# Scan states of the odd directions kept in PSUM, a later place for the product with C, and a PSUM accumulator for the depthwise taps

## The edit

In the scan, the recurrence of an odd direction writes its states over the exponentials in dA (PSUM) and no longer over g. ScalarE turns them back from there, and does so for both odd directions before it writes the next exponentials into that buffer. GpSimd may refill a g buffer of an odd direction when its recurrence is done, no longer when it was turned back. The product with C of the state before stands behind the recurrence of direction 0, no longer behind that of direction 1. One memset and some counts of semaphores go with it. In the depthwise stage, the accumulator of VectorE's taps is in PSUM instead of SBUF.

```diff
@@ TensorE, scan
-                            pe.wait_ge(scanned, t * U + (i + 1 + 2))
+                            pe.wait_ge(scanned, t * U + (i + 1 + RING))
@@ ScalarE, scan
             def turn_back(o, i):
-                act.activation(plain(back[:, o % HC]), turned(g[:, i % RING]), ACT.Identity).then_inc(turned_back, 1)
+                act.activation(plain(back[:, o % HC]), turned(dA[i % 2][:]), ACT.Identity).then_inc(turned_back, 1)
...
-                        act.wait_ge(scanned, t * U + (i + 1))
-                        if k == 1:
+                        act.wait_ge(scanned, t * U + (i - 1 + RING))
+                        if k % 2:
                             act.wait_ge(h_used, t * U + (i - 2 - 2 * HC + 1 + USED))
                             turn_back((i - 2) // 2, i - 2)
+                            act.wait_ge(turned_back, t * (U // 2) + (i // 2 + RING // 2))
                         act.activation(dA[i % 2][:], delta[:, s, k], ACT.Exp,
                                        scale=a_par[:, s, k * NS + n:k * NS + n + 1]).then_inc(exp_ready, 1)
-                        if k == 3:
-                            act.wait_ge(h_used, t * U + (i - 2 - 2 * HC + 1 + USED))
-                            turn_back((i - 2) // 2, i - 2)
@@ GpSimd, scan
                             if k % 2:
-                                pool.wait_ge(turned_back, t * (U // 2) + (i // 2 + 1))
+                                pool.wait_ge(scanned, t * U + (i + 1))
@@ VectorE, scan
-                v.tensor_tensor_scan(y, x, y, 0.0, ALU.mult, ALU.add).then_inc(scanned, 1)
+                v.tensor_tensor_scan(x if k % 2 else y, x, y, 0.0, ALU.mult, ALU.add).then_inc(scanned, 1)
...
-            v.sem_inc(scanned, 2)
+            v.sem_inc(scanned, RING)
...
                             recur(i, k, t * U + i)
-                            if k == 1:
+                            if k == 0:
                                 m = (n - 1) % NS
@@ depthwise
-        acc = a.sb("acc", [P, L])
...
         ps = [a.ps(f"ps{b}", [P, L]) for b in range(NB)]
+        acc = a.ps("acc", [P, L])
```

More of the change, by code:

```diff
@@ L504, in _ @@
             pe.wait_ge(const_loaded, 16)
-            pe.wait_ge(cleared, 6)
+            pe.wait_ge(cleared, 5)
             pe.wait_ge(c_loaded, 16 * NB)
@@ L667, in _ @@
                             make_a(1 - s, t * 2 + 2)
-            act.wait_ge(scanned, U * TILES + 2)
+            act.wait_ge(scanned, U * TILES + RING)
             act.wait_ge(h_used, U * TILES - 1 - 2 * HC + 1 + USED)
@@ L676, in _ @@
         def _(pool):
-            pool.memset(g[:, RING - 1], 0.0).then_inc(cleared, 1)
             pool.sem_inc(g_ready, 1)
@@ L733, in _ @@
             v.memset(pick[:], 0.0).then_inc(cleared, 1)
-            v.sem_inc(scanned, 2)
+            v.sem_inc(scanned, RING)
             v.wait_ge(const_loaded, 16)
             v.tensor_scalar(minus[:], ident[:], -1.0, None, ALU.mult).then_inc(cleared, 1)
-            v.wait_ge(cleared, 5)
+            v.wait_ge(cleared, 4)
             v.memset(pick[0:1, :], 1.0).then_inc(cleared, 1)
@@ L742, in _ @@
             v.wait_ge(c_ready, NB)
-            v.wait_ge(cleared, 6)
+            v.wait_ge(cleared, 5)
             for b in range(NB):
```

## What the kernel has to compute

```python
# block 1: four directions (rows, columns, and both reversed), 1536 channels, 16 states, 1024 positions
xs = concat([stack([x_flat, x_wh]), flip(stack([x_flat, x_wh]))])     # k = 0..3
delta = softplus(dt_proj(x_dbl) + bias);  A = -exp(A_logs)
def step(h, inp):                      # over the 1024 positions
    h = exp(dt * A) * h + (dt * ut) * bt
    return h, sum(h * ct, axis=-1)     # product with C, sum over the 16 states
y = out_y[0] + flip(out_y[2]) + transpose(out_y[1]) + transpose(flip(out_y[3])) + D * xs terms
# block 3
filt = sum_i weights[i] * padded[ks] * mask[ic]                       # 768 filters of 7 x 7
x = x + conv(group_norm(x), filt, groups=768, pad=3)
```

## The kernel as it stood

| what | value |
|---|---|
| median of three runs | 8485.96 us |
| profiled execution: time, span | 8485.1 us, 8483.3 us |
| scan recurrences, first start to last end | 688.2 to 5129.3 us |
| 1000 to 4900 us, busy: DVE, ACT, POOL, PE | 3405.8, 3492.3, 3391.0, 2885.8 us |
| granted TensorE clock there | 0.89 of full |
| depthwise taps on VectorE, first to last start | 6709.1 to 7322.0 us |
| GpSimd's additions there (L1816) | 3198 ns mean |

### Profiler output for the unedited kernel

One profiled execution on the slowest core, in us unless ns is written; L12 is line 12 of the kernel. 1 busy time (PEld: TensorE's weight loads), 2 busy tenths in 40 slices (PEclk: granted clock), 3 DMA queues, 4 the chain that ended last, 5 costly groups with the idle time before them and its releaser, 6 DMA issues. The chain is left out here.

```text
span 8483.3 us, 82342 instructions
## 1 busy us (share of the span) xinstructions
PE 6659.6 (79%) x27762; PEld 3999.5 (47%) x27762; DVE 5924.8 (70%) x4670; ACT 5233.6 (62%) x4759; POOL 4377.1 (52%) x1819
## 2 busy tenths in 40 slices
PE   8987777777777777777777777999788866499999
PEld 3434555555555555555555553444344322245554
DVE  5436888888888888888888884311797599602552
ACT  1127889998888999888889983101686133102551
POOL 0007888888888888888888882100000266300000
PEclk9988888888889888988888888999899887799999
DMA  2111111111111111111111113012211000022112
GB/s 80 69 66 45 50 55 57 55 53 52 57 50 55 58 54 54 54 55 53 56 54 55 55 50 142 34 36 37 42 31 54 4 0 0 18 75 67 45 45 71
DMA packets 192730, 432.94 MB, mean 51 GB/s; under 512 B 70635, under 2 KB 75243, under 8 KB 192188
## 3 DMA queue, kind: packets, MB, share of 16 engines
q1 hardware_dynamic: 192396, 428.64, 15.5%
HBM read 341.15 MB, written 87.43 MB: 51 GB/s over the span
## 5 line engine op out<-in xcount | busy, mean ns | idle before, releaser
L703 POOL TENSOR_TENSOR scan_g<-scan_b_row,scan_dtu 128x1024 f32<-128x1024 f32 x1536 | 3612.5, 2380 | 575.4 <-PE scan_states L474 494.6
L714 DVE TENSOR_TENSOR_SCAN scan_g<-scan_dA,scan_g 128x1024 f32<-128x1024 f32 x1536 | 3463.5, 2280 | 636.6 <-ACT scan_dA L634 619.2
L634 ACT ACTIVATE scan_dA<-scan_delta,scan_a_par 128x1024 f32<-128x1024 f32 x1536 | 1681.7, 1112 | 165.3 <-DVE scan_g L714 164.0
L596 ACT ACTIVATE scan_back<-scan_g 128x1024 f32<-128x1024 f32 x769 | 1543.7, 2007 | 149.8 <-DVE scan_g L714 148.1
L474 PE MATMUL scan_states<-scan_ident,scan_back 128*128 128x128 f32 x6144 | 999.3, 315 | 581.4 <-ACT scan_back L596 580.9
L474 PE MATMUL scan_states<-scan_ident,scan_g 128*128 128x128 f32 x6144 | 965.4, 309 | 577.5 <-DVE scan_prod L720 577.2
L474 PEld LDWEIGHTS scan_states<-scan_ident,scan_back 128*128 128x128 f32 x6144 | 823.5, 163 | 892.4 <-ACT scan_back L596 803.2
L474 PEld LDWEIGHTS scan_states<-scan_ident,scan_g 128*128 128x128 f32 x6144 | 820.7, 161 | 824.3 <-issue 824.3
L1503 DVE TENSOR_REDUCE att_top<-att_ps_s 128x1 f32<-128x1024 f32 x320 | 390.8, 1221 | 245.6 <-PE att_ps_s L1404 211.9
L1854 DVE SCALAR_TENSOR_TENSOR dw_acc<-dw_pad,dw_cur,dw_acc 128x1024 f32<-128x1024 f32 x240 | 556.2, 2318 | 8.4
L1830 PE MATMUL dw_ps<-dw_pad,dw_diag 128*128 128x512 f32 x816 | 382.7, 631 | 185.3 <-ACT dw_diag L1770 104.8
(11 more groups left out here) (196 smaller groups left out, 8279.0 us busy)
## 6 DMA issues: line engine op xcount, KB each, us to landing
scan_b_row<-xdbl_dram SPq DMA_DIRECT2D x384, 512.0 KB, 3.6
scan_xc<-xc_dram SPq DMA_DIRECT2D x25, 512.0 KB, 3.1
y_dram<-scan_yt SPq DMA_DIRECT2D x25, 512.0 KB, 5.4
z_dram<-pin_zt SPq DMA_DIRECT2D x24, 512.0 KB, 2.7
xc_dram<-pin_xc SPq DMA_DIRECT2D x24, 512.0 KB, 4.0
out_y<-y_dram SPq DMA_DIRECT2D x4, 3072.0 KB, 11.1
out_z<-z_dram SPq DMA_DIRECT2D x4, 3072.0 KB, 12.3
proj_o<-o SPq DMA_DIRECT2D x8, 1536.0 KB, 6.7
```

What stands on the lines that cost most here:

```text
L596: act.activation(plain(back[:, o % HC]), turned(g[:, i % RING]), ACT.Identity).then_inc(turned_back, 1)
L634: act.activation(dA[i % 2][:], delta[:, s, k], ACT.Exp, scale=a_par[:, s, k * NS + n:k * NS + n + 1]).then_inc(exp_ready, 1)
L703: pool.tensor_tensor(turned(unit) if k % 2 else plain(unit), plain(b_row[:, n % 2]), plain(dtu[:, k]), ALU.mult).then_inc(g_ready, 1)
L714: v.tensor_tensor_scan(y, x, y, 0.0, ALU.mult, ALU.add).then_inc(scanned, 1)
```

## Measured

Run time went down by 3.6%.

The kernel after takes 8178.38 us (median of four runs, 8172.47 to 8182.54), against 8485.99 us before on the same chip: a ratio of 0.9637 (95% interval 0.9621 to 0.9654), 308 us less. The profiled execution took 8172.47 us, with a span of 8170.7 us.

The account below looks back on a forecast made before the run. Both changed stages were taken as bound by VectorE or what feeds it. About 140 us off the scan and about 245 off the depthwise stage were to give 8100 us, between 7980 and 8240.

Parts of the forecast that it names:

- The scan's part: Scan: a state goes from 11.56 to 11.2 us, 0.36 x 384 = 140 us off.
- Depthwise: Depthwise stage: accumulator in PSUM ends contention of two SBUF operands; a piece goes from 51 to 30 us, about 245 off.
- Turning back out of PSUM: Scan, ScalarE: a turned read takes 1.1 us from PSUM, 2.0 from SBUF; frees 768 x 0.9 = 690 us.
- ScalarE's part in it: Scan: VectorE's time beyond its own work is mostly waiting for ScalarE's exponentials, 619 us in all.
- The step that failed: the product with C: Scan: product, one unit earlier, waits for turn and eight transposes, 0.2 to 0.3 us more than the covering recurrence.
- a busy TensorE and ScalarE's table loads together: Scan: ScalarE's table loads and busy TensorE are included in reckoning 11.2 us for a state, without a separate figure.
- The turn ahead of the exponentials: Scan, direction 3: chain from recurrence over turn to exponentials takes 2.6 us against a 2.28 recurrence; about 0.4 us lost.

## Review

### Why the prediction was right in its sum and too hopeful in the scan

The kernel went from 8485.99 to 8178.38 us, 308 us less. The main cause is the depthwise accumulator: with its move to PSUM alone, the kernel before gained 245 us (8491.16 to 8246.23 us), four fifths of the whole. The scan's part gave the other 60-odd us, less than half of the 140 us forecast. 8100 us had been forecast, with 7980 to 8240 as the range. The measured time lies in it because the larger part came out as forecast.

- **Depthwise, forecast about 245 us, measured 245.** The forecast read from the taps' durations (1.27 us at best, 3.24 in the median), and from GpSimd's additions (3198 ns here, against about 2380 ns for its multiplications in the scan), that VectorE and GpSimd get in each other's way as long as a tap has two inputs in SBUF. That held. In the kernel before, the 116 taps that ran wholly beside a GpSimd addition took 3.25 us in the median, and the 93 with none beside them 1.28. With the running sum in PSUM every tap took 1.27 to 1.29 us and the additions fell to 2365 ns. Where the running sum was read from SBUF and written to PSUM, the median tap was 3.25 us; where it was read from PSUM and written to SBUF, no tap was over 1.29 us, beside GpSimd's additions too. The second SBUF input costs the 2 us, not the write. That the two figures meet to the microsecond is partly luck: the forecast's own sum, 12 pieces of 21 us, makes 252.
- The Trainium skill's page "SBUF — State Buffer", section "Who interferes with whom", says that a VectorE instruction with two SBUF inputs contends with a GpSimd instruction that reads SBUF, and that one with at most one SBUF input, outside the 2-port modes, does not. The trace agrees on both counts, with 3.25 and 1.28 us. The same page of the Trainium skill also says that the loser blocks for the whole instruction; taps of 3.25 us, shorter than 1.28 + 2.37 = 3.65, leave that open.
- **Turning back out of PSUM, forecast 1.1 us each, measured 1.02.** The length came from another instruction with the same turned read of PSUM. It freed 756 us of ScalarE. None of that is a gain in itself: what counts is VectorE's idle time, which fell only from 562 to 497 us in the scan. The forecast put ScalarE's part in it at 619 us, but 86 of these are one wait ahead of the first recurrence, outside the stretch that it divided into states.

Where VectorE's idle time in the scan lies, in us, by the instruction that it stands ahead of. A tile has sixteen states, and a state four recurrences, told apart here by their order, and one product. The wait ahead of the first recurrence is left out.

| ahead of | before | after | product back at direction 1 | turn of direction 1 left out |
|---|---|---|---|---|
| recurrence of direction 0 | 98 | 20 | 12 | 13 |
| recurrence of direction 1 | 437 | 0 | 65 | 0 |
| recurrence of direction 2 | 0 | 0 | 0 | 0 |
| recurrence of direction 3 | 15 | 217 | 162 | 98 |
| product with C | 15 | 261 | 9 | 186 |

- **The step that failed: the product with C.** Moved ahead by one unit (one direction of one state), it was to wait 0.2 to 0.3 us per state, since one recurrence of 2.28 us covers most of a turn and eight transposes of 1.04 us together. It waited (195.5 + 65.7) / 384 = 0.68 us. In eleven of a tile's sixteen states the term held: there the product waited 0.16 to 0.25 us in the median. The other five hold 195 of the 261 us. In three of them TensorE was in the middle of work for the next tile; one time, four wide matmuls of 3.07 us together made the product 1.93 us late. In the fourth the product waited 2.7 us for a free product buffer, because it now came before TensorE had added the product that held it, and in the fifth, the next one, it waited 0.86 us while TensorE was still adding products. The forecast had not counted the buffer, and for a busy TensorE and ScalarE's table loads together it had allowed only some 0.2 us per state. A state took 4380 / 384 = 11.4 us instead of the forecast 11.2, and 0.2 x 384 = 77 us is nearly all of the 78 by which the forecast missed.
- **The early product was hardly needed either.** It stood there to fill the time while ScalarE turns back and makes the exponentials of direction 1. With the product at its old place and all else of the change kept, direction 1 waited 65 us for them, not 437 as before the change: the rest of the change had done most of the work there. That kernel took 7982.74 us, some 199 us less than with the early product. Without this one move the scan would have gained about 0.0309 of the time, 262 us (0.9712 - 0.9403), where it gained about 63.
- **The turn ahead of the exponentials, forecast 0.4 us per state at direction 3.** The place was right, and the total of 217 us (0.56 per state) was not far off, but it came in another way. The forecast added the chain from recurrence to exponentials up to 2.6 us, against 2.28 for the recurrence beside it, and so lost time in every state. The chain takes 2.24 us, and in eight of the sixteen states the median wait is 0.07 to 0.16 us. In four others ScalarE loads a table (1.28 us) between turn and exponentials, and direction 3 waits 1.35 us each time, 130 us in all; in the last four it reads the raw steps of the next tile there, 72 us. With the turn left out the waits with a table load fell to 0.47 us and the whole to 98. So the turn uses up the chain's slack, and what ScalarE does for the next tile then shows almost in full.

### What to carry to other kernels

Look at the minimum and the median of one instruction side by side: 1.27 against 3.24 us for one shape said that another engine was in the way, and moving one input to PSUM got the difference back for both engines. Before a consumer is moved forward to fill a gap, ask when its own input is ready, on the in-order engine that makes it and with all that this engine does in between, and how many free buffers its output has at the new place. A sum for the usual state is not enough: here most of the lost time lay in the few states of a tile in which an engine also worked for the next tile. When a change frees a crowded engine and the time hardly moves, list the waits of the bounding engine before and after: here, in 3600 us of the scan, 246 us left the wait for exponentials and 209 came back as waits of the product for TensorE.

### What the runs showed of the hardware

ScalarE's turned read (columns of a 32 x 32 image, 128 x 1024 f32) takes 2007 ns out of SBUF and 1024 out of PSUM, where a plain copy of the same size takes 1006, so it costs next to nothing extra there. The Trainium skill's page "SBUF — State Buffer", in the section "Door 1: The DMA port swizzle", has SBUF lines of 16 bytes and a penalty for accesses that change lines, which fits the 2007 ns. For PSUM the same page of the Trainium skill names lines of 8 bytes and slower matmuls at non-contiguous patterns; ScalarE's read shows no such loss.

In the kernel after, a recurrence that writes PSUM in place takes 2293 ns and one that writes SBUF 2264. That the place of the output costs the 29 ns is not shown: direction 1 took 2291 ns before the change, into SBUF, and 2288 after it, into PSUM. The first tap of a piece, a product with a scalar, takes the opposite side: 746 ns in the median into SBUF before the change, and 1280 ns into PSUM after, 12 x 0.53 = 6 us that the stage gave back.
